# Sixteen one-column bias products moved from one attention's row blocks to another's

### Which function is being tuned?

```python
h3 = _ln(x, ln3_g, ln3_b)              # third layer; _ln ends in "* g + b"
hg = h3 @ ff_w1 + ff_b1                # 128 -> 1024
a, g = jnp.split(hg, 2, axis=-1)
x = a * jax.nn.gelu(g, approximate=False) @ ff_w2 + ff_b2 + x
...
x = _layernorm(x + ca, ln2_g, ln2_b)   # fourth layer
h = x @ w12.T + b12                    # 128 -> 1024
a, b_ = jnp.split(h, 2, axis=-1)
ff = jax.nn.silu(a) * b_ @ w3.T + b3
```

### What does the change do?

`FOLDS` keeps the 8 folds of the attention layers, so that 2 stand behind each of the same four row blocks. The 16 feed-forward folds become `LATE_FOLDS`. They are issued 4 at a time behind every second row block of lane 0 of the first quantised attention, in the first quad alone, and write bank 0. VectorE adds them to the biases there (`F1B`), behind the last row maximum of that lane, where it had done so before the recurrence. ScalarE waits for `f1_biased` before the first feed-forward block.

```diff
--- before.py
+++ after.py
@@ -43,7 +43,7 @@
 FOLDS_0 = [("l0_k", "l0_b1"), ("l0_q", "l0_b1"), ("l0_v", "l0_b1"), ("l0_in", "l0_b2")]
 FOLDS = [("l1_o", "l1_bv"), ("a1_k", "l2_b1"), ("a1_q", "l2_b1"), ("center", "l1_b"), ("a2_q", "l2_b2"),
          ("sa_o", "sa_bv"), ("ca_o", "ca_bv"), ("ca_q", "l3_b1")]
-FOLDS += [(f"l2_f1_{t}", "l2_b3") for t in range(2 * FT)] + [(f"l3_f1_{t}", "l3_b2") for t in range(2 * FT)]
+LATE_FOLDS = [(f"l2_f1_{t}", "l2_b3") for t in range(2 * FT)] + [(f"l3_f1_{t}", "l3_b2") for t in range(2 * FT)]
 FOLD_AT = 384
 DERIVED = ["l0_k", "l0_q", "l0_v", "l0_in", "l0_o"] + [w for w, _ in FOLDS] + ["l1_x", "l1_q", "a1_x", "sa_x", "ca_x", "f3_x"]
 
@@ -394,7 +394,7 @@
 EVENTS = """center var proj rows cols den out maxt spread weighed turned returned inner
 square square1 logvar dev rstd exp den_read den_log inverse levels gate kmb packed packed_q repacked staged high mid kq
 scaled grown carried spun gained given normed summed stream read queries kread qb kb klb km vb vread vq rowmax maxhi maxparts mt o top split
-quantised gated rest rest_k part u result derived taken""".split()
+quantised gated rest rest_k part u result derived taken f1_biased""".split()
 
 
 def build(nc, xT, ctxT, probsT, mask, maskT, weights, narrow, vectors, steps, biases, cf, cb, outT):
@@ -902,6 +902,8 @@
                     last.then_inc(*sig["rows"].one(l))
                     if a.hd == 16 and quad[0] == QUADS - 1 and l >= 2:
                         fold(len(FOLDS) // 4)
+                    if a is A_A1 and l == 0 and quad[0] == 0 and (t, g) in a.row_groups[1::2]:
+                        late_folds(a.row_groups.index((t, g)) // 2, len(a.row_groups) // 2)
 
             def fold(n):
                 if folds[0] == 0:
@@ -911,6 +913,14 @@
                     mm(BANK[3][:, FOLD_AT + i:FOLD_AT + i + 1], fold_weight(weight), vec(bias),
                        start=True, stop=True).then_inc(folds_done, 1)
                 folds[0] += n
+
+            def late_folds(i, n):
+                if i == 0:
+                    claim([4], "f1_biased", ALL)
+                each_time = len(LATE_FOLDS) // n
+                for k in range(i * each_time, (i + 1) * each_time):
+                    weight, bias = LATE_FOLDS[k]
+                    mm(BANK[0][:, k:k + 1], fold_weight(weight), vec(bias), start=True, stop=True).then_inc(folds_done, 1)
 
             def keys_and_queries(a, l):
                 if a.quant:
@@ -1386,6 +1396,8 @@
             def inner(name, l, g):
                 gate, func = (1, ACT.Gelu) if name == "l2" else (0, ACT.Silu)
                 r = ring()
+                if name == "l2" and quad[0] == 0 and l == g == 0:
+                    act.wait_ge(*sig["f1_biased"].next("act", ALL))
                 act.wait_ge(*sig["inner"].next("act", l))
                 for t in range(2):
                     i = gate * FT + 2 * g + t
@@ -1412,6 +1424,7 @@
             tables()
             act.wait_ge(ready, 1)
             for q in range(QUADS):
+                quad[0] = q
                 other_layers(e, q)
 
         @block.vector
@@ -1667,6 +1680,10 @@
                         v.tensor_copy(high, most).then_inc(*sig["maxhi"].one(l))
                         dve.wait_ge(*sig["maxhi"].last())
                         v.tensor_tensor(low, most, high, ALU.subtract).then_inc(*sig["maxparts"].one(l))
+                        if a is A_A1 and l == 0 and quad[0] == 0:
+                            first = VECTORS.index("l2_bf1_0")
+                            dve.wait_ge(folds_done, len(FOLDS) + 1 + len(LATE_FOLDS))
+                            v.tensor_tensor(F1B[:, :], VEC[:, first:first + 4 * FT], BANK[0][:, 0:4 * FT], ALU.add).then_inc(*sig["f1_biased"].one(ALL))
                         if a.hd == 16 and quad[0] == QUADS - 1 and l == LANES - 1:
                             dve.wait_ge(folds_done, len(FOLDS))
                             v.tensor_copy(FOLDED[:, :], BANK[3][:, FOLD_AT:FOLD_AT + len(FOLDS)]).then_inc(*sig["derived"].one(ALL))
@@ -1810,8 +1827,6 @@
             derived(der("ca_q"), vec("ca_bq"), folded_vec("ca_q"))
             derived(der("ca_o"), vec("ca_bo"), folded_vec("ca_o"))
             derived(der("f3_x"), vec("l3_b2"), vec("l3_bf2"))
-            first = VECTORS.index("l2_bf1_0")
-            derived(F1B[:, :], VEC[:, first:first + 4 * FT], FOLDED[:, len(FOLDS) - 4 * FT:len(FOLDS)])
             dve.wait_ge(*sig["derived"].last())
             derived(der("ca_x"), vec("l3_b1"), der("ca_o"))
             v.tensor_scalar(MOD[:, :], MOD[:, :], der("l1_x"), None, ALU.add).then_inc(x_folded, 1)
```

### Where does the old version spend its time?

The page is one execution under the profiler, slowest core; times in us unless marked ns, Lnnn a source line. Parts: engine busy times, 40 slices in busy tenths (PEclk is TensorE's granted clock), DMA queues, the critical chain, the costliest instruction groups (busy, mean ns, idle before and its releaser), DMA issues.

```text
span 1230.2 us, 19578 instructions
## 1 busy us (share of the span) xinstructions
PE 972.4 (79%) x8426; PEld 585.6 (48%) x8426; DVE 605.5 (49%) x1025; ACT 579.9 (47%) x1097; POOL 9.6 (1%) x16
## 2 busy tenths in 40 slices
PE   4989999999846765688689799946666669769897
PEld 3565455544522323266556465532233248546556
DVE  2352400105387775745740625376875763870423
ACT  2314233331644684455556252463666464547354
POOL 3000000000000000000000000000000000000000
PEclk9878999998868797798799998976987789789999
DMA  7200000000000000000000000000000000000000
GB/s 210 66 1 1 1 1 1 1 1 1 1 0 1 1 1 0 1 1 1 1 2 2 2 1 18 2 1 1 1 1 1 1 1 1 1 2 3 1 2 17
DMA packets 13444, 10.74 MB, mean 9 GB/s; under 512 B 11120, under 2 KB 12272, under 8 KB 12848
## 3 DMA queue, kind: packets, MB, share of 16 engines
q1 hardware_dynamic: 13360, 9.51, 2.7%
HBM read 8.46 MB, written 1.05 MB: 8 GB/s over the span
## 4 chain that ended last, share of the span: by engine, by line
PE 58%; DVE 28%; ACT 11%; issue 1%; DMA 1%; SPq 0%; DVEq 0%; ACTq 0%
DVE MX L1654 11%; PE BANKS L983 10%; PE BANKS L1173 7%; PE RING L1159 4%; PE RING L951 4%; PE RING L1110 4%; DVE R L1712 3%; PE RING L896 2%; PE BANKS L673 2%; PE RING L680 2%; PE BANKS L1124 2%; PE BANKS L1043 2%; PE RING L840 2%; ACT R L1366 2%; PE BANKS L675 2%; PE RING L956 1%
## 5 line engine op out<-in xcount | busy, mean ns | idle before, releaser
L1341 ACT ACTIVATE R<-RING 128x1024 f32<-128x1024 f32 (+1 forms) x112 | 104.5, 961 | 190.0 <-PE RING L956 162.9
L1654 DVE TENSOR_REDUCE MX<-RING 128x4 f32<-128x1024 f32 (+2 forms) x144 | 162.0, 1159 | 30.5 <-PE RING L840 16.0
L951 PE MATMUL RING<-Q,R 64*128 64x256 bf16 (+1 forms) x640 | 102.4, 368 | 23.1 <-ACT R L1366 19.2
L1366 ACT ACTIVATE R<-RING,QSC 128x1024 f32<-128x1024 f32 x64 | 71.1, 1111 | 85.0 <-PE RING L956 84.5
L896 PE MATMUL RING<-R,Q 64*128 64x512 f32 (+2 forms) x256 | 69.1, 620 | 50.2 <-DVE MX L1654 37.1
L1703 DVE TENSOR_TENSOR ON<-BANKS,RS 128x256 f32<-128x256 f32 x32 | 13.6, 425 | 186.5 <-ACT RS L1348 186.5
L1173 PE MATMUL BANKS<-CB 128*128 128x512 bf16 x250 | 97.4, 390 | 0.0
L983 PE MATMUL BANKS<-R 128*32 128x256 f32 (+1 forms) x1152 | 85.7, 379 | 13.7 <-ACT R L1384 6.5
L1411 ACT ACTIVATE HALVES<-RING 64x8 f32<-64x8 f32 x255 | 43.7, 171 | 98.9 <-PE RING L1159 98.9
L951 PEld LDWEIGHTS RING<-Q,R 64*128 64x128 bf16 (+1 forms) x640 | 42.3, 147 | 79.3 <-ACT R L1366 35.5
L1712 DVE TENSOR_TENSOR R<-R,RING 128x2048 uint8<-128x2048 f32 x32 | 73.1, 2284 | 13.1 <-PE RING L1060 12.7
(11 more groups left out here) (232 smaller groups left out, 1580.2 us busy)
## 6 DMA issues: line engine op xcount, KB each, us to landing
W<-in_weights SPq DMA_DIRECT2D x1, 1920.0 KB, 7.3
CB<-in_cb SPq DMA_DIRECT2D x1, 1224.0 KB, 8.6
XS<-in_xT SPq DMA_DIRECT2D x1, 1024.0 KB, 5.6
R<-in_maskT SPq DMA_DIRECT2D x2, 512.0 KB, 7.9
out<-XS SPq DMA_DIRECT2D x8, 128.0 KB, 2.0
W<-in_weights SPq DMA_DIRECT2D x1, 768.0 KB, 9.4
CX<-in_ctxT SPq DMA_DIRECT2D x2, 256.0 KB, 3.9
R<-in_mask SPq DMA_DIRECT2D x1, 512.0 KB, 5.3
```

The lines of the kernel that those rows point to most:

```text
L951: mm(dst, keys, q[side], start=True, stop=False)
L1341: fn(to, of, ACT.Exp, scale=scale_of(a, a.groups[gi])).then_inc(*sig["exp"].one(l))
L1366: fn(PT_HALF[:, k % 2, g * 1024:(g + 1) * 1024], RING[0][:, :], ACT.Exp, scale=scale_of(a, a.groups[0])).then_inc(*sig["exp"].one(l))
L1654: v.tensor_reduce(dst, src, AX.X, ALU.max).then_inc(*sig["rowmax"].one(l))
```

### How long did it take before?

| | |
|---|---|
| time, median of 3 runs | 1231.11 us (1229.7 to 1251.04) |
| the profiled execution, its own time | 1231.94 us |
| the profiled execution, its span | 1230.2 us |
| TensorE products busy | 972.4 us (79%), 8426 instructions |
| VectorE busy | 605.5 us (49%) |
| ScalarE busy | 579.9 us (47%) |
| mean granted TensorE clock | 0.886 |
| chain that ended last | TensorE 58%, VectorE 28%, ScalarE 11% |
| TensorE busy, 80 to 97 us | 16.48 of 17 us |
| TensorE busy, 345 to 360 us | 3.65 of 15 us |
| VectorE busy, 345 to 360 us | 14.90 of 15 us |

### What happened to the run time?

The kernel now needs 0.54% less time.

The changed kernel takes 1224.14 us (median of 8 runs, 1217.58 to 1244.31) against 1230.4 us for the kernel before on the same chips. The ratio is 0.9946, with a 95% interval of 0.9921 to 0.997: 0.5% faster. Of every kernel some executions are over 1.5% longer than its fastest; the ratios, and the medians, ranges and counts from here on, leave these out (so counted, the two medians are 1229.46 and 1222.97 us).

What follows compares the result with a forecast made beforehand. The folds' old place was taken as bound by TensorE, the new one by VectorE. Saving 7.1 us less 0.3 us leaves 6.8 us, with the new place free and the clock keeping all: 1224.5 us, range 1219 to 1229.

Steps and rivals of the forecast that it cites:

- The price of the folds: First layer's four row blocks: taking out 32 of 48 fold instructions at 0.22 us saves 7.1 us, 6.8 us after 0.3 us returns.
- the term of 0.3 us: End of that stretch: VectorE's last row maximum and the copy of the folds no longer hide, giving back about 0.3 us.
- the new place is free: Quantised attention: 1.8 us of folds behind every second row block are hidden in TensorE's 2.68 us of idle time.
- The small addition on VectorE: Quantised attention: one small addition on VectorE is hidden, since it falls into TensorE's transposition.
- The clock: TensorE's rise from 1.2 to 2.4 GHz behind the moved folds: could give back up to 3.2 of the 6.8 us.
- the first: Clock case held likelier: the rise comes as long after the last fold as before, so all 6.8 us stay.
- The rival of 1235 us: Folds delay quantised attention's row blocks by 1.8 us four times, clock returns 3.2 us, a later stretch falls to 1.2 GHz.

### Why was the prediction right?

**What made the kernel faster** is that 32 short TensorE instructions left a stretch where VectorE and ScalarE waited for TensorE and went to one where TensorE waited for VectorE. In the trace, the way from the first row block of the first layer's second quad to the start of the recurrence fell from 44.65 to 37.90 us: 6.75 us. VectorE's wait for the last row block there fell from 3.11 to 1.40 us. With the 16 folds issued at both places the stretch was 44.61 us again. The medians of the whole kernel differ by 6.3 us (1230.4 and 1224.14 us), but that this comes so near to 6.75 us is in part luck: in the pair of traces after was also 3.2 us faster ahead of the change and 3.9 us slower behind the recurrence, and executions with a like mean clock differ by 3 us between the two kernels, while the changed one has the higher clock more often.

**The price of the folds** was forecast as 32 x 0.22 = 7.1 us, less 0.3 us at the end where VectorE's last row maximum no longer hides: 6.8 us. The trace shows 6.75 us. The sum is right, but the term of 0.3 us isn't made as forecast. TensorE does wait for VectorE's last row maximum and the small operations behind it now, but for 0.59 us, where it had waited 0.52 us: 0.07 us more. The rest is that the four fold instructions left behind a row block take 0.94 us and not 4 x 0.22 = 0.88, so that each of the four groups gave up 1.71 us (2.65 - 0.94). An instruction with one column costs 0.22 us at 1.2 GHz, and a product is two of them. The page "TensorE: Matmul & The Clock Gate" of the Trainium skill, in "Back-to-back issue gap", says that the spacing in a stream of weight load and product pairs is set by both operations; the trace agrees, since the 128x128 weight loads of the twelve one-column instructions alone are busy for 2.63 of their 2.65 us.

**That the new place is free** was forecast from an idle time of 2.68 us between row blocks against 1.8 us of folds. It held in each test with four folds behind a block. The eight row maxima took 12.88 us with the folds and without them, and in the kernel before with nothing but the late folds added, whose ratio to it was 1.0003 (0.9984 to 1.0021). Twice as many folds cost 1.1 us for 7 us of work. More wouldn't be hidden: with them TensorE needs 4.46 us for folds and two row blocks, where VectorE takes 3.92 us. The small addition on VectorE fell into TensorE's transposition, as forecast: the copy behind it comes 2.14 us after the last row maximum, and 2.15 us before.

**The clock was the weak step.** TensorE's clock rises from 1.2 to 2.4 GHz behind the row blocks. The forecast had two cases: the rise to 2.4 GHz follows the last fold by the same time, and all is kept; or it comes at the same moment, and 3.2 us are lost. It held the first to be likelier, because one-column products leave TensorE nearly unused. In the pair of traces it looks so: fast products start 6.2 us behind the first column block in both, and with the late folds left out or doubled the way to the recurrence took 37.83 and 37.85 us, like the 37.90 us of the changed kernel. But a second trace of the same changed kernel has 4.6 us, and reached the recurrence in 36.63 instead of 37.90 us; with 8 folds put back it was 4.6 us too, and the stretch took 39.96 us where 41.4 would follow from the work. So the rise follows the work roughly, within 1 to 2 us, and not exactly. Nothing was shown on the reason given (few columns): no run told apart how busy TensorE is from how many columns it streams. The page "TensorE: Matmul & The Clock Gate" of the Trainium skill says, in "What's actually happening", that the number of slow products at a kernel's start differs between runs of the same kernel. The two traces of the changed kernel show the like for a rise in the middle of a kernel, 4.6 us against 6.2 us behind the first column block.

**The range** of 1219 to 1229 us held the median. The sum had no term for the later stages, where the clock moves the time by up to 4.5 us from one trace to the next, and so it is partly luck that the median came so near to 1224.5 us: from the third layer's feed-forward to the fourth's the traces have 184.72 us before, 188.45 us after, and 183.90 us in the second trace of the changed kernel. One program gives both, so that the 3.7 us aren't a fixed cost of the change; single executions of the changed kernel ran from 1217.6 to 1229.3 us, with a mean granted clock from 0.893 down to 0.882 (one more of them, at 0.849, took 1235.5 us). The rival of 1235 us, which had the folds delay the row blocks four times, is refuted by the 12.88 us.

**What stays open**: the kernel with the folds at both places came to 1.0029 (1.0005 to 1.0053), some 4 us above the kernel before. The late folds by themselves aren't the cause (1.0003). It differs from the kernel before in where VectorE makes the feed-forward biases and in ScalarE's wait for them. Seven of its nine executions had a mean clock of 0.879 to 0.883, where most of the kernel before lie at 0.883 to 0.886, and at a like clock it is still 4 to 5 us above. Its one trace shows no cost of its own, apart from 68 us of the recurrence at 1.2 GHz that made this execution one of its slowest: from the quantised attention's first row maximum to the end it took 880.19 us, as one trace of the changed kernel (880.24). But that stretch took 888.04 us in the other trace of the changed kernel, and 884.12 us in the trace of the kernel before. The granted clock differs there, and these 4 us either way are as large as what is to be explained. Whether the changed order of the small operations makes some of these patterns of the clock more frequent, or chance does, isn't shown. The same holds for the share of executions at a mean clock of 0.889 or more, 9 of 18 of the changed kernel against 2 of 51 of the kernel before. None of it touches the 6.75 us of the changed stretch, but it is a reason not to read the whole kernel's time more finely than some 4 us.

### What carries over to other kernels?

Price small preparatory work by who waits for it where it stands, not by its size: 16 products of one column were worth 0.5% of a 1.2 ms kernel, with TensorE's busy time unchanged. The stretch itself lost 6.75 us. Look for a stretch where another engine sets the pace, and compare the idle time between two blocks (2.68 us here) with the piece that is put there (1.8 us); split the work to fit. Where the clock of TensorE changes during a kernel, measure the stretch that was changed rather than the whole: the whole scattered by some 12 us here, the stretch by 1.3 us.

### What did the runs show of the hardware?

A one-column product of 4-byte numbers costs far from nothing: 0.22 us an instruction at 1.2 GHz, two instructions a product, against 0.29 us for one that streams 256 columns (four in 1.15 us).

One and the same program has its slow stretches at other places from one execution to the next. In one execution of the changed kernel the recurrence took 150.67 us and in another 153.93 us, and the way from the eight row maxima to the third layer's feed-forward took 184.73 and 180.53 us. A gain or loss of a few us in a stage that a change doesn't touch, seen in one pair of traces, says nothing about the change.
